# Row maxima of two attention blocks: the shift of the transposed scores by head instead of by group

## What was changed

The row maxima are written as F32R, a rounded form of float32, with no rest, and are no longer turned. Per head and query tile, one column of `negmax`, repeated 128 times with a stride of zero, is the stationary tile of a matmul, and the identity is what moves: each row of the output then holds the tile's 128 maxima, and they are added to the transposed scores in PSUM. In the first block the moving identity is repeated for both key tiles, so each head has two such matmuls of 256 columns; in the second they have 128 and 192 columns. The shift of a head waits for that head's maximum alone. The bank of the turned maxima joins the ring of the transposed scores, which now has four. The order on TensorE is: three heads' scores, the same three heads' transposed scores, and then for each head its shift, followed by the scores and the transposed scores of the head three further on. Eight matmuls on zeros go in the first block and three in the second. The rest of three of the eight chunks of W1 is computed on GpSimd instead of VectorE, and ScalarE rounds chunk 4 after the last exponential instead of after the third.

```diff
-MAX_GROUPS = ((0, 1, 2), (3, 4, 5), (6, 7))
-S_RING, T_RING = 3, 3
+S_RING, T_RING = 3, 4
...
 DRIVE = {
...
-    "l1_prep": 0, "l1_after_qkt": 3, "l1_after_s3": 2, "l1_after_turn0": 4, "l1_after_turn1": 2, "l1_after_pv": 0, "l1_after_o": 4, "l1_after_on": 3,
+    "l1_prep": 0, "l1_after_qkt": 3, "l1_after_pv": 0, "l1_after_o": 4, "l1_after_on": 3,
...
-    "l3_prep": 40, "l3_after_qkt": 3, "l3_after_s3": 0, "l3_after_turn0": 3, "l3_after_turn1": 0, "l3_after_pv": 0, "l3_after_o": 4, "l3_after_on": 3,
+    "l3_prep": 40, "l3_after_qkt": 3, "l3_after_pv": 0, "l3_after_o": 4, "l3_after_on": 3,
...
-        picks = {n: sb(f"pick_of_{n}", [P, n, P], F32R) for n in sorted({len(g) for g in MAX_GROUPS})}
+        shift_ident = sb("shift_ident", [P, 2 * WIN + P], F32R)
...
-        W1_CHUNKS = FT // FPC
+        W1_CHUNKS, W1_ON_POOL = FT // FPC, 3
...
-        negmax = sb("negmax", [P, NT, HEADS])
-        shift_T = [sb(f"shift_T{g}", [P, NT, 2 * len(us)]) for g, us in enumerate(MAX_GROUPS)]
-        shift = [sb(f"shift{g}", [P, N], F32R) for g in range(len(MAX_GROUPS))]
+        negmax = sb("negmax", [P, NT, HEADS], F32R)
...
             @block.gpsimd
...
-                for rows in shift:
-                    nc.gpsimd.memset(rows[:, :].bitcast(F32), 0.0).then_inc(s_zero, 1)
...
+                for c in range(W1_ON_POOL):
+                    pool.wait_ge(s_w1h, c + 1)
+                    nc.gpsimd.tensor_tensor(W1_lo[:, FPC * c:FPC * (c + 1), :], W1[:, FPC * c:FPC * (c + 1), :],
+                                            W1_hi[:, FPC * c:FPC * (c + 1), :], ALU.subtract).then_inc(s_w1p, 1)
...
-                pool.wait_ge(s_sp[3], len(MAX_GROUPS))
+                pool.wait_ge(s_nm[3], HEADS)
...
             @block.tensor
...
-                    def shifts(u, g, n):
-                        to = bank[S_RING + 1 + u % T_RING]
-                        i = MAX_GROUPS[g].index(u)
-                        for kt in range(NT):
-                            cols, queries = spans(kt)
-                            ins = nc.tensor.matmul(to[:, cols], picks[n][:, i, :], shift[g][:, queries],
-                                                   start=False, stop=(kt == NT - 1), skip_group_check=True)
+                    def shifted(u):
+
+                        pe.wait_ge(s_nm[L], u + 1)
+                        to = bank[S_RING + u % T_RING]
+                        for t in range(NT):
+                            of_tile = negmax[:, t, u:u + 1].broadcast_to([P, P])
+                            if not windowed:
+                                ins = nc.tensor.matmul(to[:, :].rearrange("p (k n) -> p k n", k=NT)[:, :, T(t)], of_tile,
+                                                       shift_ident[:, None, 2 * WIN:].broadcast_to([P, NT, P]),
+                                                       start=False, stop=(t == NT - 1), skip_group_check=True)
+                            elif t == 0:
+                                nc.tensor.matmul(to[:, 0:P], of_tile, shift_ident[:, 2 * WIN:], start=False, stop=False, skip_group_check=True)
+                            else:
+                                ins = nc.tensor.matmul(to[:, P:2 * KEYS], of_tile, shift_ident[:, :], start=False, stop=True, skip_group_check=True)
                         ins.then_inc(s_T[L], 1)
-
-                    def turn_shift(g):
...
-                    def shifted(us):
...
-                    for u in range(0, 3):
+                    for u in range(S_RING):
                         scores(u)
-                    for u in range(0, 3):
+                    for u in range(S_RING):
                         scoresT(u)
-                    scores(3)
+                    for u in range(HEADS):
+                        shifted(u)
+                        if u + S_RING < HEADS:
+                            scores(u + S_RING)
+                            scoresT(u + S_RING)
                     pe.wait_ge(s_v[L], 1 if L == 1 else NT)
-                    drive(f"l{L}_after_s3", 7)
-                    scores(4)
-                    scores(5)
-                    turn_shift(0)
-                    drive(f"l{L}_after_turn0", 7)
-                    shifted((0, 1, 2))
...
                     values(0, bank[7])
...
             @block.scalar
...
-                    keep_shift(0)
-                    exponentials((0, 1, 2))
-                    keep_shift(1)
-                    exponentials((3, 4, 5, 6, 7))
+                    for u in range(HEADS):
+                        act.wait_ge(s_T[L], u + 1)
+                        nc.scalar.activation(ET[:, u, 0:width], bank[S_RING + u % T_RING][:, 0:width], ACT.Exp,
+                                             scale=HD ** -0.5).then_inc(s_E[L], 1)
+                    if L == 1:
+                        round_W1(W1_CHUNKS // 2)
...
             @block.vector
...
-                for n, pick in picks.items():
...
+                nc.vector.memset(shift_ident[:, WIN:2 * WIN].bitcast(F32), 0.0)
+                nc.vector.tensor_copy(shift_ident[:, 0:WIN], ident[:, 0:WIN]).then_inc(s_picks, 1)
+                nc.vector.tensor_copy(shift_ident[:, 2 * WIN:], ident[:, :]).then_inc(s_picks, 1)
...
-                        n = len(us)
-                        dve.wait_ge(s_nm[L], us[-1] + 1)
-                        link(nc.vector.tensor_copy(shift_T[g][:, :, 0:n].bitcast(F32R), negmax[:, :, us[0]:us[0] + n]))
-                        nc.vector.tensor_tensor(shift_T[g][:, :, n:2 * n], negmax[:, :, us[0]:us[0] + n], shift_T[g][:, :, 0:n],
-                                                ALU.subtract).then_inc(s_sp[L], 1)
-                    last = len(MAX_GROUPS) - 1
-                    dve.wait_ge(s_spT[L], last + 1)
-                    nc.vector.tensor_copy(shift[last][0:2 * len(MAX_GROUPS[last]), :], bank[S_RING][0:2 * len(MAX_GROUPS[last]), 0:N]).then_inc(s_sh[L], 1)
-
-                    if L == 1:
-                        rest_of_W1(range(0, 3))
+                    for u in range(HEADS):
+                        dve.wait_ge(s_S[L], u + 1)
+                        nc.vector.tensor_reduce(negmax[:, :, u], bank[u % S_RING][:, 0:width].rearrange("p (t k) -> p t k", t=NT),
+                                                AX.X, ALU.max, negate=True).then_inc(s_nm[L], 1)
...
-                rest_of_W1(range(3, 5))
+                rest_of_W1(range(W1_ON_POOL, 5))
```

More of the change, by code:

```diff
@@ L197, in build @@
         s_r0, s_rb, s_mm, s_gm, s_xn0 = (sem("l0_" + n) for n in ("r", "r_biased", "moments", "group_moments", "xn"))
-        (s_qk, s_vp, s_v, s_hi, s_lo, s_qkT, s_QKv, s_QKa, s_S, s_nm, s_sp, s_spT, s_sh, s_T, s_E, s_PV, s_ov0, s_ov1, s_oB, s_on,
+        (s_qk, s_vp, s_v, s_hi, s_lo, s_qkT, s_QKv, s_QKa, s_S, s_nm, s_T, s_E, s_PV, s_ov0, s_ov1, s_oB, s_on,
          s_oT, s_oTs, s_y) = ({L: sem(f"l{L}_{n}") for L in (1, 3)} for n in (
-            "qk_projected", "v", "v_kept", "hi", "lo", "qkT", "QK_kept_vector", "QK_kept_act", "scores", "negmax", "shift_split", "shiftT", "shift_kept",
+            "qk_projected", "v", "v_kept", "hi", "lo", "qkT", "QK_kept_vector", "QK_kept_act", "scores", "negmax",
             "scoresT", "exp", "PV", "o_low_kept", "o_high_kept", "o_turned", "o_scaled", "oT", "oT_kept", "y"))
@@ L206, in build @@
         s_xl = {k: sem(f"ln{k}_xn_rest") for k in FFN_NORMS}
-        s_w1h, s_w1l, s_wgh, s_wgl, s_exh, s_exl = (sem(n) for n in (
-            "W1_rounded", "W1_rest", "Wg_rounded", "Wg_rest", "experts_rounded", "experts_rest"))
+        s_w1h, s_w1l, s_w1p, s_wgh, s_wgl, s_exh, s_exl = (sem(n) for n in (
+            "W1_rounded", "W1_rest", "W1_rest_pool", "Wg_rounded", "Wg_rest", "experts_rounded", "experts_rest"))
         s_S2, s_E2, s_ri2, s_O2, s_r2 = (sem("l2_" + n) for n in ("scores", "exp", "rinv", "O", "r_centred"))
@@ L473, in scoresT @@
                                              start=(not windowed and kt == 0), stop=False, skip_group_check=True)
-                    def shifts(u, g, n):
-                        to = bank[S_RING + 1 + u % T_RING]
-                        i = MAX_GROUPS[g].index(u)
-                        for kt in range(NT):
-                            cols, queries = spans(kt)
-                            ins = nc.tensor.matmul(to[:, cols], picks[n][:, i, :], shift[g][:, queries],
-                                                   start=False, stop=(kt == NT - 1), skip_group_check=True)
-                        ins.then_inc(s_T[L], 1)
@@ L484, in turn_shift @@
-                    def turn_shift(g):
[L486 to L491, removed]
-                    def shifted(us):
[L495 to L498, removed]
+                    def shifted(u):
+                        pe.wait_ge(s_nm[L], u + 1)
+                        to = bank[S_RING + u % T_RING]
+                        for t in range(NT):
[8 more added lines that the diff above has]
```

(37 more changed lines are left out.)

## The program it belongs to

```python
def attention_of_an_image(x, W_qkv, b_qkv):          # first block: 8 heads of 16, 256 tokens
    q, k, v = ...                                     # 1x1 convolution of the normalised x
    attn = einsum('bhnd,bhdm->bhnm', q, k) * head_dim ** -0.5
    attn = softmax(attn, axis=-1)
    out = einsum('bhnm,bhmd->bhnd', attn, v)
...
    sw_mask = (j <= i) & (j > i - 32)                 # second block: a sliding window of 32 keys
    logits = einsum('bthc,bshc->bhts', q, k) / sqrt(16)
    logits = where(sw_mask, logits, -inf)
    attn = softmax(logits, axis=-1)
    out = einsum('bhts,bshc->bthc', attn, v)
```

## Where the time went without the edit

| what | value |
|---|---|
| time, three runs | 112.89, 113.21, 113.24 us; median 113.21 us |
| span of the profiled execution, slowest core | 111.9 us (all cores: 109.5 to 111.9 us) |
| granted TensorE clock, profiled core | 1.000 of full speed over the span |
| TensorE (PE) busy | 99.8 us, 89% of the span |
| VectorE (DVE) busy | 79.9 us, 71% |
| ScalarE (ACT) busy | 59.9 us, 54% |
| GpSimd (POOL) busy | 33.9 us, 30% |
| chain of work that ended last, by engine | PE 64%, DVE 21%, ACT 7%, issue 4%, DMA 3% |

### One profiled run, no edit

The page is one execution under the profiler, slowest core; times in us unless marked ns, Lnnn a source line. Parts: engine busy times, 40 slices in busy tenths (PEclk is TensorE's granted clock), DMA queues, the critical chain, the costliest instruction groups (busy, mean ns, idle before and its releaser), DMA issues.

```text
span 111.9 us, 2071 instructions; the slowest of 8 cores (109.5 to 111.9 us)
## 1 busy us (share of the span) xinstructions
PE 99.8 (89%) x729; PEld 83.7 (75%) x729; DVE 79.9 (71%) x230; ACT 59.9 (54%) x134; POOL 33.9 (30%) x73
## 2 busy tenths in 40 slices
PE   6799988698998899799999999899669999889990
PEld 4378878577866577798999989698559897659860
DVE  5355787699658879699999995359886644465761
ACT  5024006947723643458999999447475563313700
POOL 7900018740000000019997877108000063000000
PEclk9999999999999999999999999999999999999999
DMA  2899999920000000000000000000000000000001
GB/s 83 98 281 270 328 316 334 315 111 0 0 0 6 0 0 0 0 3 0 9 0 0 0 0 0 0 6 3 0 0 0 0 6 0 0 0 0 6 0 47
DMA packets 1532, 6.21 MB, mean 56 GB/s; under 512 B 305, under 2 KB 882, under 8 KB 1266
## 3 DMA queue, kind: packets, MB, share of 16 engines
q1 hardware_dynamic: 1378, 5.95, 18.4%
q10 hardware_dynamic: 144, 0.13, 0.4%
HBM read 5.95 MB, written 0.13 MB: 54 GB/s over the span
## 4 chain that ended last, share of the span: by engine, by line
PE 64%; DVE 21%; ACT 7%; issue 4%; DMA 3%; ACTq 0%; DVEq 0%
PE bank L647 13%; PE bank L640 6%; PE bank L480 4%; DMA xs<-in_x 3%; PE bank L642 3%; PE bank L507 3%; PE bank L527 3%; PE bank L714 3%; PE bank L472 2%; PE bank L396 2%; PE bank L756 2%; DVE negmax L1003 2%; PE bank L365 1%; ACT ET L830 1%; DVE stats L1031 1%
## 5 line engine op out<-in xcount | busy, mean ns | idle before, releaser
L340 POOL TENSOR_TENSOR h_s<-ET 128x256 f32<-128x256 f32 x25 | 17.6, 738 | 28.9 <-ACT ET L891 28.3
L365 PE MATMUL bank<-drive_in 128*128 128x256 bf16 x169 | 24.1, 285 | 1.1 <-DVE drive_in L930 1.1
L365 PEld LDWEIGHTS bank<-drive_in 128*128 128x128 bf16 x169 | 17.3, 104 | 3.9 <-DVE drive_in L930 1.1
L1122 DVE TENSOR_TENSOR z_s<-bank,PB 128x1024 f32<-128x1024 f32 (+1 forms) x17 | 18.9, 1154 | 0.0
L891 ACT ACTIVATE ET<-z_s,l2w 128x512 f32<-128x512 f32 x26 | 16.7, 708 | 1.6 <-DVE z_s L1122 1.6
L647 PE MATMUL bank<-h_s,W 128*128 128x256 f32 x64 | 17.2, 380 | 0.1
L640 PE MATMUL bank<-XN_C,W_hi 128*128 128x256 f32 x32 | 12.6, 395 | 0.0
L647 PEld LDWEIGHTS bank<-h_s,W 128*128 128x128 f32 x64 | 10.7, 189 | 0.9 <-issue 0.3
L1003 DVE TENSOR_REDUCE negmax<-bank 128x2 f32<-128x512 f32 (+1 forms) x16 | 8.5, 585 | 2.9 <-PE bank L449 1.9
L640 PE MATMUL bank<-XN_C,W_lo 128*128 128x256 f32 x32 | 9.0, 281 | 0.0
L642 PE MATMUL bank<-XN_lo,W_hi 128*128 128x256 f32 x32 | 8.9, 283 | 0.0
(11 more groups left out here) (268 smaller groups left out, 206.1 us busy)
## 6 DMA issues: line engine op xcount, KB each, us to landing
W<-in_W SPq DMA_DIRECT2D x2, 2048.0 KB, 15.1
exw<-in_exw SPq DMA_DIRECT2D x1, 836.0 KB, 19.2
l3w<-in_l3w SPq DMA_DIRECT2D x1, 304.0 KB, 5.5
l1w<-in_l1w SPq DMA_DIRECT2D x1, 256.5 KB, 5.2
xs<-in_x ACTq DMA_DIRECT2D x1, 128.0 KB, 3.3
out<-XN_T SPq DMA_DIRECT2D x1, 128.0 KB, 1.7
wd<-in_wd SPq DMA_DIRECT2D x1, 64.5 KB, 3.1
wbc<-in_wbc SPq DMA_DIRECT2D x1, 64.0 KB, 2.4
```

The source lines that it names most:

```text
L340: nc.gpsimd.tensor_tensor(h_s[:, f % H_RING, :], g_s[:, f % G_RING, 0, :], g_s[:, f % G_RING, 1, :], ALU.add).then_inc(s_hp, 1)
L365: nc.tensor.matmul(bank[b][:, 0:N], drive_in[:, 0:P], drive_in[:, :], start=True, stop=True)
L1122: nc.vector.tensor_tensor(z_s[:, pair % Z_RING, tiles, :, :], up[:, tiles, :, :].broadcast_to(shape), PB[:, None, :, :].broadcast_to(shape ...
```

## Forecast, written ahead of the run

Two chains of waits set the time where the change acts: the maxima's way to TensorE in the first block, the same stops with TensorE nearly always busy in the second. 113.2 - 3.1 - 1.2 = 108.9, plus 0.1 frictions: 109.0 us, range 108.1 to 110.7.

## On the chip

The kernel now needs 2.9% less time.

The changed kernel takes 109.75 us against 113.05 us for the kernel before, measured side by side: a ratio of 0.9707, with a 95% interval of 0.9673 to 0.9741. That is 3.3 us less, give or take 0.4. (One of the four runs of the changed kernel took 117.04 us, with the cores of one die at a granted clock of 0.85 to 0.89; it counts in the median and not in the ratio, and the three others took 109.55 to 109.90 us.) The profiled execution took 109.55 us, with a span of 107.8 us on its slowest core.

The account below looks back on a forecast made before the run.

Parts of the forecast that it names:

- the stops of the maxima: Both blocks: maxima pass split, turn and copy before the shifts; first block's values start 9.05 us after its first scores.
- TensorE sets the pace of the first block: First block, per head: three TensorE steps of 0.24 us, 0.72 us together, against a maximum of 0.63 us on VectorE.
- The first block starts its values 3.1 us earlier: Rounds end near 26.55 us; last maximum 0.63 and shift 0.24 give 27.4, against a values start at 30.56 before.
- The second block gains 1.2 us: Five rounds of 0.24 + 0.33 + 0.33 end near 90.6 us, three shifts at 91.35, against 92.53 before.
- The other moves fall into idle time: Three W1 chunks on GpSimd and chunk 4 later on ScalarE fill idle time; no term in the forecast time.
- The sum: Whole kernel: 113.2 - 3.1 - 1.2 = 108.9 us, with 0.1 kept for frictions: 109.0 us.
- The way to a slower kernel: 32 repeated-column tiles at 0.24 us instead of 0.12 lose 3.8 us of gain; at 0.36, 116.7 us; chance of slower 0.04.

## Looking back

### Why the prediction was right, and where its terms were off

**The main cause.** The kernel is 3.3 us faster (113.05 to 109.75 us) because the row maxima reach TensorE without being split, turned through PSUM and copied back. With the new form in TensorE's order of before and a ring of three banks, the kernel took 110.08 us, 3.0 us less than before. That kernel also had the smaller moves of the change: the matmuls on zeros dropped, which alone changed nothing (113.15 us), W1's rest on GpSimd, which gains nothing (109.37 us without it), and the rounding of W1's chunk 4 on ScalarE put behind the last exponential, which was not tried alone and may hold up to 0.5 us. So the form is worth 2.5 to 3.0 of the 3.3 us. From the other side, one more copy of 0.27 us on each of four such ways made the kernel before 1.0 us slower. This is what was forecast: 109.0 us, in a range of 108.1 to 110.7, with the stops of the maxima as the source; the gain was forecast at 4.2 us and is 0.9 us smaller.

That the maxima have to take this way when they are turned agrees with the Trainium skill, "TensorE: Matmul & The Clock Gate", Part 4: a full 128 by 128 transpose on TensorE lands in PSUM, so a copy has to follow. In the chain of waits of the kernel before, a group's turn took 0.28 us in the first block, and a copy on ScalarE 0.37 us in the second.

**TensorE sets the pace of the first block.** The forecast had 0.72 us for a head, three steps of 0.24. The trace has 0.71 to 0.73 us. Right.

**The first block starts its values 3.1 us earlier.** It was 2.8 us (9.05 to 6.29 us behind the first scores). The missing 0.3 to 0.4 us are at the end: the last maximum was in the chain with 0.70 us instead of 0.63, and the last shift, after TensorE had stood still for it, took 0.51 us instead of 0.24. The forecast priced a step behind a wait with its pace in a stream. The same step made an expectation miss by more: with three banks for the transposed scores a round took 1.42 us, not 1.17, because two matmuls behind a wait took 0.50.

**The second block gains 1.2 us.** The forecast put this down to the turns, the wait for the copy and three matmuls on zeros. The zeros have no part in it: with them left out of the kernel before, the block took 9.5 us as before. The start of the values product came 1.2 us earlier to the digit, but its end only 0.9 us. The forecast followed TensorE's queue and stopped at the start of the product. Head by head, the last three shifts come within 0.7 us, the exponentials of those heads take 1.10 us, and the second half of the product waited 0.35 us for the last. With the old order in this block alone the wait was gone, and the product ended 0.27 us sooner.

**The other moves fall into idle time.** This step missed twice. The rounding of W1's chunk 4 on ScalarE did not lie in idle time before: it was in the chain of waits with 0.51 us, between the third exponential and the copy of the second group's maxima, and TensorE stood idle 0.47 us for that copy. Moving it may have given up to 0.5 us of the first block's 2.8; the forecast had this inside its 3.1, as it counted the first block from the whole old path. And W1's rest on GpSimd cost 0.2 us: VectorE stood idle 0.25 us ahead of one step before the second block, in each of the four kernels that have the work on GpSimd and in none of the four others. The cause of that wait stays open. With the work back on VectorE the kernel took 109.37 us.

**The sum.** Forecast were 3.1 + 1.2 - 0.1 = 4.2 us. In the traces, from the first projection to the end, it is 95.4 - 91.9 = 3.5 us: 2.8 in the first block, 0.9 in the second, 0.2 given back between them. The measured 3.3 agree with it within their interval.

**The way to a slower kernel.** A stationary tile that is one column repeated 128 times was said to load or multiply slowly, if anything went wrong. It does neither. Here are the load and the matmul of the shift, in the kernel before and then in the changed one (duration in ns as least, median and greatest, then first and last start):

```profile
L480 PEld LDWEIGHTS bank<-shift,pick_of x32: 186/190/192, 25.2 to 92.2; 128*128 128x128 f32 x32
L480 PE MATMUL bank<-shift,pick_of x32: 258/282/390, 25.2 to 92.3; 128*128 128x256 f32 x16, 128*128 128x160 f32 x8, 128*128 128x128 f32 x8
```

```profile
L481 PEld LDWEIGHTS bank<-shift_ident,negmax x16: 185/188/192, 22.3 to 26.8; 128*128 128x128 f32 x16
L481 PE MATMUL bank<-shift_ident,negmax x16: 275/279/386, 22.5 to 27.0; 128*128 128x256 f32 x16
```

**What the change's name suggests and what did not carry it.** Serving the heads one by one gives 0.7 us in the first block and takes 0.3 us in the second. It also needs the fourth bank: with three, the changed kernel took 115.15 us, slower than before; in the order by groups three were enough for 110.08 us. And the 11 matmuls on zeros that went with the change weighed nothing: without them the kernel before took 113.15 us.

### What to carry to other kernels

When values that lie along the partitions are needed along the columns, only to be added to a PSUM tile, and may be rounded (here a softmax's shift, as F32R), a matmul with the column itself repeated as stationary tile and the identity as moving tile does it in one step; look for a turn and a copy in the chain of waits, for these are what it saves. Look there as well for work of another kind that stands in an engine's queue ahead of the copy, as the 0.51 us of rounding did here. A finer order than by groups pays only where the ring behind it is deep enough, and its last steps should be followed through to the engine that uses them. Price a step that comes after a wait with its full duration, and only those in a stream with their pace.

### What the runs showed of the hardware

- A repeated column loads like a full tile: 188 ns for 128 float32 columns read with a stride of zero, against 190 ns for a plain tile. The values' tiles of 32 columns loaded in about 110 ns, the turned maxima's of 4 to 6 columns in 81 to 87 ns. That the columns set the time of a load is also what the Trainium skill has under "TensorE: Matmul & The Clock Gate", LDWEIGHTS. Its figure of columns over 1.2, by which an estimate for 128 columns is 107 ns, fits the bf16 loads here (104 ns) and neither the float32 ones of 128 columns (190 ns) nor those of 4 to 6, for which the measurement decides.
- Two matmuls of 256 columns take 0.24 us of TensorE's stream, but 0.50 from a standstill to the release of the next engine.
- Two copies of 6 by 256 out of PSUM on ScalarE, back to back, cost 0.27 us for the second, where a single one took 0.36.
- With 11 of the kernel's 169 matmuls on zeros left out, all of them in the two blocks, the granted clock stayed at 1.00 from 20 to 92 us.
